# First batch's taps in two halves, its second half behind the next batch's norm, and the second shared block's start, a sum and some splits moved

## The diff under test

- The taps and the SiLU of batch 0 are made over tokens 0 to 255 first, and over tokens 256 to 511 within chunk 0 of the mixer. The products of chunk 0 wait for the first half, those of chunk 2 for the second.
- The norm of batch 1 comes before the mixer of batch 0 on VectorE, and the low part of the output weights goes into its chunk 1.
- `front_z(0, 2)` and `front_z(0, 3)` go behind the first chunk's segments on TensorE, and on ScalarE into chunk 0.
- `front_exp(0)` and `front_log(0)` come earlier on ScalarE, and the sums of batch 0 come before z on TensorE.
- The input weights lie in memory as two contiguous pieces, and the second comes behind two small loads.
- The second run of filler products on TensorE is 20 long instead of 6.
- In the drain, block 4 of the first shared pass moves one step forward, and the first block of the next pass, `gate_up(0, 1, 0)`, is put around the last router logits.
- The sum behind the fourth pass goes behind the first gate product of the fifth, and the splits numbered 22 to 27 move: 22 to 26 end one or two blocks earlier, 27 goes behind routed tile 1's gate products.

```diff
-IDLE = (16, 6)
+IDLE = (16, 20)
...
-                  ((12, 13), (14,), (15, 16), (17,)), ((18, 19), (), (20,), (21,)), ((22,), (23,), (24, 25), (26, 27)))
+                  ((12, 13), (14,), (15, 16), (17,)), ((18, 19), (), (20,), (21,)), ((22, 23), (24, 25), (26,), ()))
...
-        EARLY = {3: (0,), 4: (1, 2), 5: (3,), 6: (4,)}
+        EARLY = {3: (0,), 4: (1, 2), 5: (3, 4)}
...
-            sp_.dma_start(w_in_s[:, :, DI:], w_in_d[:, :, DI:]).then_inc(w_in_loaded, 16)
-            sp_.dma_start(w_in_s[:, :, 0:DI], w_in_d[:, :, 0:DI]).then_inc(w_z_loaded, 16)
+            sp_.dma_start(w_in_s[:, 0:REST], w_in_d[:, 0:REST]).then_inc(w_in_loaded, 16)
             sp_.dma_start(conv_s[:], conv_d).then_inc(small_loaded, 16)
             sp_.dma_start(head_s[:], head_d).then_inc(small_loaded, 16)
+            sp_.dma_start(w_in_s[:, REST:], w_in_d[:, REST:]).then_inc(w_z_loaded, 16)
...
         @block.scalar
+            def half_silu(half, first=0, end=CF):
+
+                lo = half * SEQ // 2
+                for m in range(first, end):
+                    act.wait_ge((half_step, conv_step)[half], 6 * (m // 2) + 5 + m % 2)
+                    part = xcs[0][:, m, lo:lo + SEQ // 2]
+                    act.activation(part, part, ACT.Silu).then_inc((half_ready, xc_ready)[half], 1)
...
+                    if b == 0 and c == 0:
+                        front_z(0, 2)
+                        front_z(0, 3)
                     if more and c == 0:
                         front_turned(b + 1)
+                    if b == 0 and c == 0:
+                        half_silu(1)
...
+            front_exp(0)
             front_feature(0, 0)
             front_feature(0, 1)
-            front_exp(0)
+            front_log(0)
             for m in range(2, CF):
                 front_feature(0, m)
-            front_log(0)
-            for z in range(CH):
-                front_z(0, z)
             front_cs_high(0)
             front_sums(0)
-            front_silu(0, 0, CF)
+            front_z(0, 0)
+            front_z(0, 1)
+            half_silu(0)
...
-            routed_tile(1, 1, True, (28, 29))
+            routed_tile(1, 1, True, (27, 28, 29))
...
         @block.vector
+            def half_taps(half, m2):
+
+                lo = half * SEQ // 2
+                step = (half_step, conv_step)[half]
+                for j, w in enumerate(range(TAPS - 2, -1, -1)):
+                    for i in range(2):
+                        m = 2 * m2 + i
...
+                        part = xcs[0][:, m, lo:lo + SEQ // 2]
+                        dve.scalar_tensor_tensor(part, xp[:, m, w + lo:w + lo + SEQ // 2], conv_w(m, w), part,
+                                                 ALU.mult, ALU.add).then_inc(step, 1)
...
-                    if more and c == 0:
+                    if more and c == 0 and b:
                         front_norm(b + 1)
...
+                    if b == 0 and c == 0:
+                        half_taps(1, 0)
+                        half_taps(1, 1)
+                    if b == 0 and c == 1:
+                        dve.wait_ge(wout_split, 1)
+                        dve.tensor_tensor(woutl[:], w_out_s[:], wouth[:].bitcast(F32), ALU.subtract).then_inc(wout_split, 1)
                     if more and c == 0:
                         front_low(b + 1)
+                    if b == 0 and c == 0:
+                        half_taps(1, 2)
...
-            front_taps(0, 0)
             front_dt_log(0)
-            front_taps(0, 1)
+            half_taps(0, 0)
             front_dt(0)
-            front_taps(0, 2)
+            half_taps(0, 1)
             front_segments(0)
             front_sums(0)
+            half_taps(0, 2)
...
-            scores(0, 0)
-            dve.wait_ge(wout_split, 1)
-            dve.tensor_tensor(woutl[:], w_out_s[:], wouth[:].bitcast(F32), ALU.subtract).then_inc(wout_split, 1)
             dve.wait_ge(u_loaded, 16)
             front_stats(1)
+            scores(0, 0)
+            front_norm(1)
...
                 gated(par, q, 0)
                 if before_it:
-                    if par:
-                        dve.wait_ge(added, TILES * par)
+                    if before_it[0]:
+                        dve.wait_ge(added, TILES)
                     add_shared(*before_it)
...
-            add_shared(0, CH - 1)
-            shared_and_split(1, 0, None, SPLITS[2])
+            shared_and_split(1, 0, (0, CH - 1), SPLITS[2])
...
-            routed_tile(0, True)
+            turned(0)
+            for third in range(PARTS):
+                gated_tile(1, third)
+            part_low_of(6, 3)
+            expert_loaded(2)
+            turned_in(2)
...
         @block.tensor
...
+                        if c == CH + 2:
+                            gate_up(0, 1, 0, (0,))
...
+                        if c == CH + 2:
+                            gate_up(0, 1, 0, (1,))
...
-            pe.wait_ge(wz_split, 2)
-            for z in range(CH):
-                front_z(0, z)
             pe.wait_ge(const_ready, 5)
             front_sums(0)
+            pe.wait_ge(wz_split, 2)
+            front_z(0, 0)
+            front_z(0, 1)
             pe.wait_ge(diag_ready, 4)
             segments(0, 0, 0)
             turn_x(0, 0)
             products(0, 0)
             segments(0, 0, 1)
+            front_z(0, 2)
+            front_z(0, 3)
...
-            gate_up(0, 1, 0)
```

More of the change, by code:

```diff
@@ L22 @@
 DIN = 2 * DI + 2 * NS + HEADS
+REST = KT * (DIN - DI)
 NE, NSH, INTER = 8, 2, 640
@@ L82, in mb @@
             return mamba.enter_context(nc.sbuf_tensor(name, shape, dt))
-        w_in_s = mb("w_in_s", [P, KT, DIN])
+        w_in_s = mb("w_in_s", [P, KT * DIN])
+        w_rest, w_z = w_in_s[:, 0:REST].rearrange("p (k n) -> p k n", k=KT), w_in_s[:, REST:].rearrange("p (k n) -> p k n", k=KT)
         w_out_s = mb("w_out_s", [P, XT, DM])
@@ L238, in program @@
             sem(n) for n in ("y_ps", "y1_ready", "y2_ready", "yg_ready", "ms_ready", "vary_ready", "rstdy_ready", "ygt_ps", "ygh_ready", "ygl_ready", "attn_ps"))
+        half_step, half_ready = sem("half_step"), sem("half_ready")
         w_z_loaded, wz_split = sem("w_z_loaded"), sem("wz_split")
@@ L535, in _ @@
             act.wait_ge(w_in_loaded, 16)
-            act.activation(winh[:, :, DI:], w_in_s[:, :, DI:], ACT.Copy).then_inc(win_split, 1)
-            act.activation(w_dt[:, :, 0:HEADS], w_in_s[:, :, DIN - HEADS:], ACT.Copy).then_inc(win_split, 1)
+            act.activation(winh[:, :, DI:], w_rest, ACT.Copy).then_inc(win_split, 1)
+            act.activation(w_dt[:, :, 0:HEADS], w_rest[:, :, DIN - DI - HEADS:], ACT.Copy).then_inc(win_split, 1)
             def front_turned(b):
@@ L705, in _ @@
             act.wait_ge(w_z_loaded, 16)
-            act.activation(winh[:, :, 0:DI], w_in_s[:, :, 0:DI], ACT.Copy).then_inc(wz_split, 1)
+            act.activation(winh[:, :, 0:DI], w_z, ACT.Copy).then_inc(wz_split, 1)
             act.wait_ge(small_loaded, 64)
@@ L853, in front_taps @@
                                                  ALU.mult, ALU.add).then_inc(conv_step, 1)
+            def half_taps(half, m2):
[4 more added lines that the diff above has]
+                        m = 2 * m2 + i
+                        if j == 0:
+                            dve.wait_ge(acc0_ready, m + 1)
+                        else:
+                            dve.wait_ge(step, 6 * m2 + 2 * (j - 1) + i + 1)
+                        part = xcs[0][:, m, lo:lo + SEQ // 2]
+                        dve.scalar_tensor_tensor(part, xp[:, m, w + lo:w + lo + SEQ // 2], conv_w(m, w), part,
+                                                 ALU.mult, ALU.add).then_inc(step, 1)
             def front_dt_in(b):
@@ L1047, in _ @@
             dve.wait_ge(win_split, 2)
-            dve.tensor_tensor(winl[:, :, DI:], w_in_s[:, :, DI:], winh[:, :, DI:].bitcast(F32), ALU.subtract).then_inc(win_split, 1)
-            dve.tensor_tensor(w_dt[:, :, HEADS:], w_in_s[:, :, DIN - HEADS:], winh[:, :, DIN - HEADS:].bitcast(F32), ALU.subtract).then_inc(win_split, 1)
+            dve.tensor_tensor(winl[:, :, DI:], w_rest, winh[:, :, DI:].bitcast(F32), ALU.subtract).then_inc(win_split, 1)
+            dve.tensor_tensor(w_dt[:, :, HEADS:], w_rest[:, :, DIN - DI - HEADS:], winh[:, :, DIN - HEADS:].bitcast(F32), ALU.subtract).then_inc(win_split, 1)
             front_low(0)
             dve.wait_ge(wz_split, 1)
-            dve.tensor_tensor(winl[:, :, 0:DI], w_in_s[:, :, 0:DI], winh[:, :, 0:DI].bitcast(F32), ALU.subtract).then_inc(wz_split, 1)
+            dve.tensor_tensor(winl[:, :, 0:DI], w_z, winh[:, :, 0:DI].bitcast(F32), ALU.subtract).then_inc(wz_split, 1)
             dve.wait_ge(small_loaded, 64)
@@ L1399, in turn_x @@
                 toks = slice(c * P, (c + 1) * P)
-                if c == 0:
+                if b == 0 and c == 0:
+                    pe.wait_ge(half_ready, XT)
+                elif c == 0 or b == 0 and c == CH // 2:
                     pe.wait_ge(xc_ready, CF * b + XT)
```

(5 more changed lines are left out.)

## What the kernel has to compute

```python
zxbcdt = layernorm(x) @ W_in.T                        # z 512, xBC 768, dt 8
xconv = conv_b + sum(xpad[:, w:w + L, :] * conv_w[:, w] for w in range(4))
xBC = silu(xconv)                                     # x 512, B 128, C 128
...                                                   # scan over the sequence, 8 heads
y = rms(y * silu(z)) * norm_w @ W_out.T;  x = x + y
h = layernorm(x)
top2 = top_k(sigmoid(h @ w_router.T), 2)              # of 8 experts
x = x + routed(h, top2) + sum(silu(h @ sg[j]) * (h @ su[j]) @ sd[j] for j in range(2))
```

## Where the time went without the edit

| what | before |
|---|---|
| time, median of 3 runs (lowest, highest) | 690.23 us (683.73, 691.38) |
| profiled execution: its time, its span | 683.24 us, 681.5 us |
| mean granted TensorE clock | 0.979 |
| busy: TensorE, VectorE, ScalarE, GpSimd | 632.1, 417.4, 329.1, 229.1 us |
| taps, VectorE L852 | 72 of [128 x 512], mean 745 ns |
| sums into `res`, VectorE L1095 | 32, median 415 ns |
| quarter splits, VectorE L1218 | 1.15 us each at 363.34 us |

### Its profile

The page is one execution under the profiler, slowest core; times in us unless marked ns, Lnnn a source line. Parts: engine busy times, 40 slices in busy tenths (PEclk is TensorE's granted clock), DMA queues, the critical chain, the costliest instruction groups (busy, mean ns, idle before and its releaser), DMA issues.

```text
span 681.5 us, 12677 instructions
## 1 busy us (share of the span) xinstructions
PE 632.1 (93%) x3888; PEld 549.3 (81%) x3889; DVE 417.4 (61%) x844; ACT 329.1 (48%) x693; POOL 229.1 (34%) x243
## 2 busy tenths in 40 slices
PE   7878989998999888999899999889999999999992
PEld 6666878877877776978788888789999999999992
DVE  4867788878877854677767766654344344434440
ACT  4754673684585443323646545344343444443441
POOL 2015246235416520001773100134264353435421
PEclk9879999999999988999999999999999999999997
DMA  7020000000000002600488786522735545643321
GB/s 243 1 94 23 9 10 17 8 9 9 17 0 17 15 16 106 254 0 2 175 318 314 285 324 201 170 33 45 262 51 144 174 102 207 190 132 54 46 25 22
DMA packets 23108, 70.24 MB, mean 103 GB/s; under 512 B 4032, under 2 KB 15296, under 8 KB 21280
## 3 DMA queue, kind: packets, MB, share of 16 engines
q1 hardware_dynamic: 14560, 59.53, 23.2%
q0 software_dynamic: 8512, 10.26, 9.3%
HBM read 44.54 MB, written 25.24 MB: 102 GB/s over the span
## 4 chain that ended last, share of the span: by engine, by line
PE 58%; DVE 9%; ACT 4%; issue 2%; DMA 2%; DVEq 1%; POOLq 0%; POOL 0%; ACTq 0%
PE bank L1332 16%; PE bank L1334 16%; PE bank L1333 16%; PE bank L1691 3%; DMA whole<-experts_dram 2%; PE bank L1450 2%; DVE gate L986 1%; DVE ring L1218 1%; ACT hh L642 1%; PE bank L1665 1%; DVE hl L988 1%; PE bank L1433 1%; PE bank L1441 1%; PE bank L1490 1%; DVEq L960 1%
## 5 line engine op out<-in xcount | busy, mean ns | idle before, releaser
L517 POOL DMA_INDIRECT out_dram<-ry,slot_rows x39 | 61.8, 1585 | 110.2 <-ACT ry L790 76.8
L1332 PE MATMUL bank<-ring,xsh 128*128 x234 | 86.5, 370 | 3.0 <-DVE xsl L1277 2.7
L1334 PE MATMUL bank<-ring,xsl 128*128 x234 | 83.1, 355 | 0.0
L1333 PE MATMUL bank<-ring,xsh 128*128 x234 | 82.8, 354 | 0.0
L774 ACT ACTIVATE rg<-bank 128x256 f32<-128x256 f32 (+1 forms) x117 | 40.9, 350 | 78.6 <-PE bank L1334 76.5
L1291 DVE TENSOR_TENSOR rh<-rg,bank 128x256 f32<-128x256 f32 (+1 forms) x117 | 44.1, 377 | 54.1 <-ACT rg L774 53.8
L507 POOL DMA_INDIRECT pair<-xn_d,slot_token x39 | 38.3, 983 | 97.6 <-PE bank L1665 68.7
L1281 DVE TENSOR_TENSOR rhl<-bank,rhh 128x512 fp32r<-128x512 f32 x39 | 27.0, 691 | 62.6 <-ACT rhh L779 62.6
L1332 PE MATMUL bank<-x2h,ring 128*128 128x512 f32 (+1 forms) x160 | 64.7, 404 | 0.0
L1333 PE MATMUL bank<-x2l,ring 128*128 128x512 f32 (+1 forms) x160 | 63.7, 398 | 0.0
L1334 PE MATMUL bank<-x2h,ring 128*128 128x512 f32 (+1 forms) x160 | 63.4, 396 | 0.0
(11 more groups left out here) (253 smaller groups left out, 1701.0 us busy)
## 6 DMA issues: line engine op xcount, KB each, us to landing
whole<-experts_dram SPq DMA_DIRECT2D x8, 1920.0 KB, 9.2
split_d<-ring SPq DMA_DIRECT2D x16, 960.0 KB, 6.1
ring<-split_d SPq DMA_DIRECT2D x4, 3840.0 KB, 12.3
ahead_of<-experts_dram SPq DMA_DIRECT2D x2, 1920.0 KB, 12.4
xn_d<-xn SPq DMA_DIRECT2D x16, 128.0 KB, 1.7
out_dram<-res SPq DMA_DIRECT2D x4, 512.0 KB, 9.2
res<-u_dram SPq DMA_DIRECT2D x1, 1536.0 KB, 9.9
w_in_s<-w_in_dram SPq DMA_DIRECT2D x1, 776.0 KB, 7.0
```

What stands on the lines that cost most here:

```text
L517: pool.indirect_dma_start(out_d, bass.IndirectOffsetOnAxis(ap=slot_rows[:, n:n + 1], axis=0), ry[:, n % 2, :], None, bounds_check=(TILES + ...
L1332: pe.matmul(out, ah, bh, start=start, stop=False)
L1333: pe.matmul(out, ah, bl, start=False, stop=False)
L1334: return pe.matmul(out, al, bh, start=False, stop=stop)
```

## On the chip

The edit cost 1.4% of the run time.

The changed kernel took 693.64 us (median of 11 runs, 691.41 to 697.32), the kernel before 687.35 us in the same comparison (11 runs, 682.37 to 694.54). The ratio is 1.0138, with a 95% interval of 1.0102 to 1.0174: the change makes the kernel 1.4% slower, which of 687.35 us is some 9.5 us. (The ratio compares undisturbed executions only; the two medians as they stand are 6.3 us apart.) The two traces differ by 10.7 us in their spans (692.2 and 681.5 us).

What follows compares the result with a forecast made beforehand. Bound before the first mixer pass by a relay between VectorE, ScalarE and TensorE, later mostly by TensorE. Front 3, drain 0 and shared passes 2 us: 5 us less, 685.2 from 690.23; predicted 685 us, 677 to 693.

Steps and rivals of the forecast that it cites:

- Fillers keep the clock up: Front, before the first mixer pass: fourteen more fillers delay dt about 1.3 us but keep features at full clock, about 1 us net gain.
- A half tap takes 0.45 us: Front: taps at 0.45 instead of 0.745 us, 18 costing 8.1 instead of 13.4 us, 5.3 us less ahead of first scores.
- VectorE is free for 4.6 of 20 us in the first chunks: First mixer pass: the second half's 8.1 us and output weights' 1.2 us partly fit VectorE's free time; about 4 us come back.
- No price for the clock in the pass: First mixer pass: the forecast's sum had no term for a fall of the granted clock there.
- strongest way to the other side: First passes and drain: VectorE has no room, 8.1 plus 1.2 us come back, clock falls in the drain; 694 us; slower 0.08.
- Front net: Front and first mixer pass together: 3 us less after gains and the about 4 us that come back.
- The lead of the first scores counts: Front: time saved ahead of the first scores, 5.3 us from taps and about 1 us from activations, entered the sum as gain.
- The drain: Drain: one more hidden block before the last split and last tile's turn only moves TensorE's wait, 0 us.
- The shared passes: Shared passes: TensorE waits 2.9 us for sums, 2.7 us for split rows; moved gate product and splits take back about 2 us.

## Afterwards

### Why the prediction was wrong

It forecast 685 us, 5 us less than the 690.23 us then measured (3 runs), within 677 to 693. The kernel took 693.64 us, 1.4% more than the kernel before, whose median over 11 runs is 687.35 us.

**The main cause.** The convolution taps over tokens 256 to 511 of batch 0 (the second half) were put into chunk 0 of the first mixer pass, on VectorE ahead of chunk 1's product with the state, for which TensorE waits. VectorE needs 8.85 us for them. That product comes 2.8 us later than before, though the first scores come 6.2 us earlier; TensorE stands idle for 4.24 us, and its granted clock is 0.50 (1.2 GHz) from 58 to 74 us, where it was 1.00 before. With the second half made over 8 tokens only, which leaves out the taps and the SiLU of the other 248, and with the rest of the change in place, the kernel took 0.9988 of the time of the kernel before, instead of 1.0138. Complete, but with both halves and z of all four chunks (the gate: its products and its SiLU) ahead of the mixer, it took 1.0011 of that time. At the scores of chunk 3, where the changed kernel is 10.0 us late, these two are 0.4 and 0.6 us early.

**How the 10.0 us are made up.** In the changed kernel the lead of 6.2 us turns into 2.8 us of delay by chunk 1's product with the state. With TensorE's two gaps filled by 11 and 25 idle products, the clock stayed at 1.00 and the pass ended 4.0 us late: so the clock is worth 6.1 us. Of these 4.0 us, 2.8 are there at chunk 2's scores, and 1.2 come behind them, where the difference of the output weights now stands in chunk 1 (2.06 us at 68.10 us in the changed kernel, ahead of the sums of dt that the next features wait for). That this difference brings the 1.2 us was not tested alone.

The Trainium skill, page "TensorE: Matmul & The Clock Gate", Part 1, calls half speed the default and says that activity releases the full clock. The rows agree in that the clock was 1.00 once the gap was filled, and 0.50 where it was not; yet in the changed kernel it then stayed at 0.50 for 16 us, for 15.37 of which the rows show TensorE busy.

**Point by point.**

- *Fillers keep the clock up, about 1 us, and delay dt by 1.3 us.* Right in size: the clock is 1.00 from 10 to 20 us instead of 0.70, the first product of dt starts at 14.15 instead of 13.19 us, and the first feature leaves its bank for ScalarE at 17.62 instead of 18.83 us. The order of the loads changed in the same place, and no run has the fillers alone.
- *A half tap takes 0.45 us; with the fillers, the activations and 1.4 us for the next batch's norm the first scores come 5.9 us earlier.* Right in size: 0.41 us a tap (2.46 us for six), and the scores of chunk 0 start 6.2 us earlier. Only the norm's statistics (1.41 us at 34.07 us) moved ahead of the scores, which wait for ScalarE there in any case (1.15 us).
- *VectorE is free for 4.6 of 20 us in the first chunks, so about 4 us come back.* This is the step that failed. Some 16 us came back (from 6.2 early to 10.0 late): 9.0 up to chunk 1's product with the state, 6.1 of clock, 1.2 behind chunk 2's scores. Idle time summed over 20 us is no room at the place where the taps stand. In the kernel before, VectorE was busy without a gap from 50.2 to 56.3 us, which is where chunk 1's product with the state stands (the row at 55.04); its idle time lay behind that, in waits for TensorE:

```profile
50.20 0.69 DVE L930 COPY state<-bank 128x512 f32<-128x512 f32 x1
50.80 0.68 DVE L943 COPY y<-bank 128x512 f32<-128x512 f32 x1
51.40 0.68 DVE L912 TENSOR_TENSOR xd<-bank,sm 128x512 f32<-128x512 f32 x1
52.00 1.91 DVE L918 TENSOR_TENSOR mt<-seg_e,gb 128x1024 f32<-128x1024 f32 x1
53.84 1.28 DVE L841 TENSOR_TENSOR xtl<-bank,xth 128x512 fp32r<-128x512 f32 x2
55.04 0.68 DVE L925 TENSOR_TENSOR y<-bank,ecstot 128x512 f32<-128x512 f32 x1
55.63 0.68 DVE L948 TENSOR_TENSOR ygl<-bank,ygh 128x512 fp32r<-128x512 f32 x1
57.03 0.69 DVE L933 TENSOR_TENSOR state<-bank,state_d 128x512 f32<-128x512 f32 x1 [0.73 <-PE bank L1433]
...
58.77 0.69 DVE L941 TENSOR_TENSOR y<-bank,y 128x512 f32<-128x512 f32 x1 [1.04 <-PE bank L1450]
```

In the changed kernel the input of chunk 1's product was ready by 51.5 us, and it started at 57.80 us, when the taps ahead of it were done. Moved behind that product and the new state, into chunk 1, the taps cost even more (11.5 us late, ratio 1.0200), as they then stood ahead of chunk 2's x.
- *No price for the clock in the pass.* Part of the same failed step: the clock there is worth 6.1 us. The forecast named a fall of the clock only for the drain, in its strongest way to the other side, at 694 us. That this figure is near the measured 693.64 us is luck: it was 3.8 us above 690.23 us, and the measured loss is some 9.5 us above a lower time before.
- *Front net: 3 us less.* Its own terms (1, 5.3 and 1 us gained, 1.4 and 4 us lost) add up to 1.9 us; measured were 10.0 us more at the end of the first pass.
- *The lead of the first scores counts.* It hardly did. z of chunks 2 and 3 had moved behind the first segments, so TensorE's first product of chunk 0 with D started at 40.72 instead of 42.43 us, 1.7 us early and no longer 6.2; and the turn of batch 1 waited 2.87 us for z's SiLUs behind a table load of 1.28 us. With both halves ahead, z in that place costs 6.4 us (5.8 us late, against 0.6 early with z ahead). In the changed kernel itself it costs nothing more: with z put back alone the ratio was 1.0136, since TensorE then waits 8.98 instead of 4.24 us for the same taps. The two delays lie side by side; the longer one counts.
- *The drain: 0 us.* Right: +10.1 us ahead of it, +10.2 us at the third block row. The last tile's turn is 2.6 us later against the rest, the second block row 1.6 us earlier.
- *The shared passes: 2 us back.* Wrong: TensorE still waits 2.9 us for the sums, and 2.5 instead of 2.7 us for the split rows; its wait for `hl` (the low part of a gate product) grew from 1.4 to 2.1 us. With only the parts behind the fourth batch's scan changed, the ratio was 1.0019 (0.9988 to 1.0049). A likely reason, not tested: the sums and the gate product must both be done before TensorE goes on, in either order.

What stays open: the 6.1 us of the clock are read from one traced execution, and they hold both falls of the clock, the short one behind the wait of 2.87 us (mean 0.57 from 50 to 54 us) and the long one at the gap of 4.24 us. With the second half over 8 tokens the wait of 2.87 us stood there and the clock was 1.00 from 42 to 74 us; with z put back alone that wait was gone, the gap was 8.98 us, and the clock was 0.50 from 58 to 74 us. So the taps' gap can bring the long spell by itself; whether 4.24 us would have done so without the wait before it was not tested.

### What to carry to other kernels

Before work is moved into an engine's idle time, look at the place in its queue, not at its busy share: what is the next instruction there that another engine waits for, and how long is this engine idle just ahead of it. A lead at one instruction is worth only what the next instruction of the slowest engine shows; follow it through the first two waits before it is put into a sum. And where a moved piece opens a gap on TensorE, count the clock behind the gap as well: here it was 6.1 of the some 16 us that came back.

### What the runs showed of the hardware

The granted clock stayed at 0.50 from 58 to 74 us although TensorE's rows show it busy for 15.37 of these 16 us; in the kernel before, the spell at 0.50 that began in a wait of 2.67 us ended within some 7 us (38 to 45 us). How long such a spell lasts, and what it slows down, decides whether it is cheap or dear.

VectorE and GpSimd slowed each other down where both ran operations with two inputs in SBUF. The difference of the output weights took 1.22 us in the kernel before, with GpSimd idle, and again 1.22 us with the second half in chunk 1, but 2.06 us in the changed kernel, where GpSimd's `xdd` ran beside it and beside the scores just before it. `xdd` took 2.07 us there and 1.04 us in the kernel before, beside operations of VectorE that read a bank of TensorE's. The rows are of the kernel before, of the one with the second half in chunk 1, and of the changed kernel:

```profile
44.44 1.22 DVE L1082 TENSOR_TENSOR woutl<-w_out_s,wouth 128x1024 fp32r<-128x1024 f32 x1
```

```profile
69.19 1.22 DVE L1068 TENSOR_TENSOR woutl<-w_out_s,wouth 128x1024 fp32r<-128x1024 f32 x1
```

```profile
66.96 1.22 DVE L949 TENSOR_TENSOR mt<-seg_e,gb 128x1024 f32<-128x1024 f32 x1 [0.43 <-ACT gb L615]
67.01 2.07 POOL L435 TENSOR_TENSOR xdd<-xd,sm 128x512 f32<-128x512 f32 x1
```

The scores, begun just before `xdd`, keep their 1.22 us, and what comes after them on either engine is late.

The taps show it as well: of the first 12 of the second half, 6.40 us in all, the two that ran while GpSimd was at work (47.91 and 49.09 us) took 1.26 us each, the ten behind them 0.47 us each; the last six, beside no operation of GpSimd, also 0.47 us each, 2.45 us in all, as each starts before the one ahead of it has ended. The Trainium skill, page "GPSIMD Engine Reference", says in section 1, Specifications, that GpSimd's access to SBUF is shared with VectorE and contended by VectorE's instructions with two SBUF inputs. The trace agrees, with these numbers.
